# Perceiver layer on one core: the second pair's context loaded ahead of later weights, and Wq and Wk turned ahead of the small parameters

## What was changed

SyncE waits for the normalised first pair and loads the second pair's context right behind proj, ahead of wo_x, wv and all that follows; the loop over the pairs starts at 2, and the empty slots of pair 1 are issued in front of it. TensorE runs 10 calls of the warm-up product instead of 20, turns Wq and Wk without waiting for the small parameters, and turns rows_in after the absorbed weights. VectorE normalises the first pair before rows_t is there, and copies rows_t behind absorbed_low. The counts on bank 7 follow.

```diff
@@ block.sync
                 sp.dma_start(proj_diag[part, part], wts["proj"]).then_inc(proj_loaded, 16)
+
+            sp.wait_ge(z_in_ready, 1)
+            sp.dma_start(ctx_in[:], ctx_v[1]).then_inc(ctx_loaded, 16)
             sp.dma_start(wo_x[:], wts["Wo"].rearrange("(c p) n -> p c n", p=P)).then_inc(weights_loaded, 16)
...
             sp.wait_ge(empty_ready, 3)
             empty_slots(0)
-            with sp.Fori(1, NG) as g:
+            empty_slots(1)
+            with sp.Fori(2, NG) as g:
                 sp.wait_ge(z_in_ready, g)
                 sp.dma_start(ctx_in[:], ctx_v[g]).then_inc(ctx_loaded, 16)
                 empty_slots(g)
@@ block.tensor
             pe.wait_ge(consts_ready, 2)
-            for _ in range(20):
+            for _ in range(10):
                 mm(ps[7][:, 0:P], ident[:], ident[:], start=True, stop=True)
-            pe.wait_ge(small_loaded, 16 * NSMALL)
-            nc.tensor.transpose(ps[7][:, 0:rows_in.shape[0]], rows_in[:], ident[0:rows_in.shape[0], 0:rows_in.shape[0]])\
-                .then_inc(bank_filled[7], 1)
             pe.wait_ge(raw_x_loaded, 16 * 2)
-            pe.wait_ge(bank_drained[7], 1)
             for name in ("Wq", "Wk"):
                 for half in range(2):
                     turn_weights(name, half)
             for bank in (0, 1, 2, 7):
-                pe.wait_ge(bank_drained[bank], 2 if bank == 7 else 1)
+                pe.wait_ge(bank_drained[bank], 1)
             for group in range(2):
                 absorb(group)
+            pe.wait_ge(small_loaded, 16 * NSMALL)
             for bank in (0, 1, 2, 7):
-                pe.wait_ge(bank_drained[bank], 3 if bank == 7 else 2)
+                pe.wait_ge(bank_drained[bank], 2)
+            nc.tensor.transpose(ps[7][:, 0:rows_in.shape[0]], rows_in[:], ident[0:rows_in.shape[0], 0:rows_in.shape[0]])\
+                .then_inc(bank_filled[7], 1)
@@ block.scalar
-                    absorbed_high(group, par, 3 if (group, par) == (1, 1) else 2)
+                    absorbed_high(group, par, 2)
@@ block.vector
             in_stats(Pair(0, 0))
-            dve.wait_ge(bank_filled[7], 1)
-            V.tensor_copy(rows_t[:], ps[7][:, 0:rows_in.shape[0]]).then_inc(bank_drained[7], 1)
-            dve.wait_ge(bank_drained[7], 1)
-            dve.sem_inc(rows_ready, 1)
             in_normalise(Pair(0, 0))
             weights_turned("Wq", 1, 1)
-            weights_turned("Wk", 1, 2)
+            weights_turned("Wk", 1, 1)
             for group in range(2):
                 for par in range(2):
                     absorbed_low(group, par, 2 * group + par + 1)
+            dve.wait_ge(bank_filled[7], 3)
+            V.tensor_copy(rows_t[:], ps[7][:, 0:rows_in.shape[0]]).then_inc(bank_drained[7], 1)
+            dve.wait_ge(bank_drained[7], 3)
+            dve.sem_inc(rows_ready, 1)
             dve.wait_ge(consts_ready, 2)
             steps(dve, even, odd)
```

## The program it belongs to

```python
x = x + xattn(layernorm(x), ctx)        # LN of latents and context, 16 heads of 64, clip(+-11), softmax, @ Wo + bo
x = x + linattn(layernorm(x))           # LN, phi(h@wq), phi(h@wk) with phi = elu(. @ proj) + 1, causal, @ wo; then LN, gelu FFN
x = x + moe(layernorm(x))               # top 1 of 8 experts: relu(x@w1[e]+b1[e])@w2[e]+b2[e]
```

## Baseline

| | |
|---|---|
| median of 3 runs | 555.46 us |
| profiled execution, its own time / its span | 555.22 / 553.4 us |
| PE busy, share of the span | 516.6 us, 93% |
| DVE busy | 393.7 us, 71% |
| ACT busy | 334.9 us, 61% |
| chain that ended last | PE 82%, DVE 6%, SPq 4%, DMA 2%, issue 2%, ACT 2% |
| granted clock, slices 1 to 4 of 40 (13.8 us each) | 0.9, 0.7, 0.7, 0.9 |
| DMA, slices 1 and 2 | 237 and 319 GB/s |

### One profiled run, no edit

How to read it: one execution, slowest core, us unless ns; L and a number is a source line. 1 busy time by engine, 2 the same in 40 slices (tenths; PEclk the granted TensorE clock), 3 DMA queues, 4 the chain that set the end, 5 groups by cost and what they waited for, 6 DMA issues and landing times.

```text
span 553.4 us, 17296 instructions
## 1 busy us (share of the span) xinstructions
PE 516.6 (93%) x6108; PEld 458.7 (83%) x6108; DVE 393.7 (71%) x1319; ACT 334.9 (61%) x633; POOL 130.6 (24%) x210
## 2 busy tenths in 40 slices
PE   6578899999999999999999999999999899888995
PEld 5566677898989898989898898889898788778994
DVE  2255766876787778778877887697758778764763
ACT  1426547746975787489648775867595593204662
POOL 5100211212131212121211211121301123542544
PEclk9779999999999999999999999999999999888998
DMA  7912302202030202022002200220001503313430
GB/s 237 319 47 83 92 1 87 88 2 87 2 89 3 87 16 72 0 86 68 17 0 86 86 0 5 80 86 3 1 1 38 157 12 116 125 59 90 106 91 15
DMA packets 37486, 36.54 MB, mean 66 GB/s; under 512 B 2514, under 2 KB 33545, under 8 KB 37432
## 3 DMA queue, kind: packets, MB, share of 16 engines
q1 hardware_dynamic: 35712, 32.49, 20.2%
q0 software_dynamic: 1632, 3.30, 2.1%
q10 hardware_dynamic: 88, 0.03, 0.0%
HBM read 15.81 MB, written 20.46 MB: 66 GB/s over the span
## 4 chain that ended last, share of the span: by engine, by line
PE 82%; DVE 6%; SPq 4%; DMA 2%; issue 2%; ACT 2%; POOL 1%; POOLq 0%; DVEq 0%
PE bank L559 14%; PE bank L561 12%; PE bank L560 12%; PE bank L628 10%; PE bank L610 6%; PE bank L619 5%; PE bank L910 4%; PE bank L917 3%; PE bank L682 3%; PE bank L666 3%; PE bank L700 3%; PE bank L693 2%; PE bank L553 2%; DMA ctx_in<-in_ctx_dram 1%; SPq L421 1%
## 5 line engine op out<-in xcount | busy, mean ns | idle before, releaser
L1000 ACT ACTIVATE t_hi<-bank 128x512 fp32r<-128x512 f32 x64 | 37.7, 598 | 57.0 <-PE bank L561 55.8
L1295 DVE SCALAR_TENSOR_TENSOR qk_t<-bank,l_parts 128x512 f32<-128x512 f32 x64 | 43.6, 687 | 21.7 <-ACT l_parts L1035 21.1
L1288 DVE TENSOR_TENSOR t_lo<-bank,t_hi 128x512 fp32r<-128x512 f32 x64 | 43.1, 689 | 20.7 <-ACT t_hi L1000 19.7
L1304 DVE TENSOR_SCALAR clipped<-bank 128x512 f32<-128x512 f32 x64 | 43.8, 685 | 16.2 <-PE bank L561 15.8
L989 ACT ACTIVATE x_parts<-bank 128x512 f32<-128x512 f32 x64 | 37.2, 593 | 25.4 <-PE bank L561 25.4
L1031 ACT ACTIVATE l_parts<-bank 128x512 f32<-128x512 f32 x64 | 38.1, 595 | 17.8 <-PE bank L561 16.0
L559 PE MATMUL bank<-lat_hi,absorbed_lo 128*128 128x256 f32 x128 | 41.2, 322 | 6.8 <-DVE t_lo L1288 4.6
L610 PE MATMUL bank<-x_parts 128*64 128x65 f32 x1024 | 43.7, 227 | 2.6 <-DVE o_x L1322 2.5
L610 PEld LDWEIGHTS bank<-x_parts 128*64 128x64 f32 x1024 | 35.0, 137 | 11.6 <-DVE o_x L1322 3.5
L1035 ACT ACTIVATE l_parts<-l_parts 128x512 f32<-128x512 f32 x64 | 40.4, 631 | 2.0
L1025 ACT ACTIVATE x_parts<-clipped 128x512 f32<-128x512 f32 x64 | 39.4, 626 | 3.5 <-DVE clipped L1304 3.4
(11 more groups left out here) (216 smaller groups left out, 1469.3 us busy)
## 6 DMA issues: line engine op xcount, KB each, us to landing
slots_dram<-empty_record SPq DMA_DIRECT2D x16, 1028.0 KB, 6.0
ctx_in<-in_ctx_dram SPq DMA_DIRECT2D x16, 128.0 KB, 2.2
qk_t<-in_L_ffn_w_dram SPq DMA_DIRECT2D x1, 2048.0 KB, 12.2
l_parts<-slots_dram SPq DMA_DIRECT2D x23, 64.5 KB, 2.0
o_l<-slots_dram SPq DMA_DIRECT2D x23, 64.0 KB
records<-in_x_dram SPq DMA_DIRECT2D x1, 896.0 KB, 9.6
qk_t<-in_L_xattn_Wq_dram SPq DMA_DIRECT2D x1, 512.0 KB, 6.8
qk_t<-in_L_xattn_Wkv_dram SPq DMA_DIRECT2D x1, 512.0 KB, 8.5
```

The source lines that it names most:

```text
L1288: V.tensor_tensor(t_lo[:, 2 * k:2 * k + 2, :], bank[:].rearrange("p (m t) -> p m t", m=2), t_hi[:, 2 * k:2 * k + 2, :].bitcast(F32), ALU.s ...
L1295: V.scalar_tensor_tensor(out=qk_t[:, 2 * k:2 * k + 2, :].rearrange("p a b -> p (a b)"), in0=bank[:], scalar=0.0, in1=phi_exp[:, k % 2, :], ...
L1304: V.tensor_scalar(clipped[:, n % 2, :], bank[:], -CLIP / SCALE, CLIP / SCALE, ALU.max, ALU.min).then_inc(drained, 1)
```

## On the chip

The edit saved 1.1% of the run time.

| | before | after |
|---|---|---|
| median, us (runs) | 555.24 (4) | 548.22 (4) |
| lowest to highest, us | 552.84 to 555.97 | 545.49 to 549.70 |
| profiled execution, its time / span, us | 555.22 / 553.4 | 545.49 / 543.8 |
| mean granted clock of the profiled execution | 0.974 | 0.986 |
| PE busy, us | 516.6 | 509.3 |

The ratio is 0.9886, with a 95% interval of 0.9857 to 0.9914: 6.3 us less (4.8 to 7.9), 7.0 us by the medians.

A forecast was written before the change was run, and what follows sets the result against it. The prediction took the chain of waits as 82% TensorE, with the head held by the second context's late load. Its sum, 3.8 + 1.0 - 0.2 - 0.6 = 4.0 us off 555.46, gave 551.5 us, range 549.2 to 554.6.

The forecast's parts named there:

- The gap of 3.8 us: Step 0, TensorE before t 2: idle 3.81 us behind the late second context; loading it earlier closes this, 3.8 us less.
- Carried to the end: Whole span: the chain of waits is 82% TensorE, so time given up in the head should be carried to the end.
- The clock, put at -0.6 us: Head: low clock may fall earlier, costing up to 2 us, or return earlier, giving about 1 us; nearly cancelling, 0.6 us lost.
- The loss from the shorter warm-up, put at up to 2 us: Before 11.3 us TensorE idles some 2 us; an earlier clock fall costs up to 2 us in turning and absorbing.
- Turning 1.0 us earlier, rows 0.2 us later: Head: weights turned from 11.4 instead of 12.45 us, 1 us less; moved rows transpose adds about 0.2 us before the latents.

## Review

### Why the prediction was right in direction and too small

The forecast was 551.5 us, 4.0 us less, range 549.2 to 554.6. Measured were 548.22 us against 555.24, ratio 0.9886 (0.9857 to 0.9914), which lies below the range; the kernel after once more, on another chip, gave 0.9891.

**Main cause of the outcome.** The second pair's context is loaded 10 us earlier (issued at 10.57 in place of 20.93 us), so VectorE does not wait 7.9 us for it in step 0 and the 3.8 us gap of TensorE is gone, with the stretch at 1.2 GHz that followed it. With this load moved alone the kernel took 548.6 us against 553.5, ratio 0.9907; with the earlier turning and the shorter warm-up alone, the load left where it was, 553.9 us, ratio 1.0006.

**The gap of 3.8 us: right.** The forecast read it off TensorE's idle time before the product that waits for the second context. In two profiled executions with the clock low equally long, one with the early load alone and one with the wait but the gap filled with unused products, the spans differ by 3.5 us and the first power of x1 (a GpSimd instruction at the end of the first pair's cross-attention) by 3.4 us, and the medians by 3.9 us.

**Carried to the end: right.** The first power of x1 moved from 64.1 to 55.5 us, the last from 438.1 to 429.5 us, 8.6 us both.

**The clock, put at -0.6 us: this is the step that failed.** The forecast set a loss of up to 2 us by the shorter warm-up against about 1 us from the gap's end and took them as nearly cancelling. In the profiled execution of before, TensorE had 0.19 us of work from 27 to 31 us, and the clock was then at 0.50 until 36.8 us, through almost six microseconds of full work. In the five profiled executions in which the gap was closed or filled that stretch was not there. Filling it with ten calls of a product that nothing reads, the wait left in place, brought the first power of x1 from 64.1 to 61.1 us (3.0 us) and the median down by 1.1 us (ratio 0.9980, 0.9961 to 0.9999), which is no more than the kernel before differed from itself (1.0021). Over the head of the profiled pair, before against after, 3.2 us are put down to the clock by difference: the first product with proj_diag (the weight loaded just ahead of the moved load) came 8.6 us earlier, of which 1.6 us is the turning and 3.8 us the gap. In the timed runs the early load alone gave 5.1 us (3.6 to 6.6), 1.3 us more than the gap. So the clock gave a gain, some 1 us by the timed runs and 3 us by the profiled ones, where the forecast put a loss of 0.6 us; its exact size in the timed runs stays open, but of the 2.3 us by which the forecast was short (6.3 against 4.0) this term is the larger part. The row at 0.50 was in the forecast's own evidence; it was not asked what TensorE did just before it fell. The Trainium skill, "TensorE: Matmul & The Clock Gate", section "What's actually happening", says that the throttled state is the default and that activity releases it. By this rule a gap can cost its own length and a slow stretch behind it, and the traces agree for the gap of 3.8 us (0.50 from 31 to 35 us with it, 1.00 with the filler). They don't for the gap of 2.4 us with the earlier turning alone: there the clock rose at about 29.5 us, while TensorE was idle, and was 1.00 behind the gap.

**The loss from the shorter warm-up, put at up to 2 us: seen once.** With the earlier turning alone, the profiled execution had the clock at 0.58 from 12 to 14.5 us, behind 2.26 us without work, and turning Wq and Wk took 3.01 us. In both profiled executions of after, behind 1.3 us without work, it took 1.97 us. With 20 warm-up calls put back into the kernel after it took 548.5 us, not distinguishable from 548.2.

**Turning 1.0 us earlier, rows 0.2 us later: nearly.** The turning moved by 1.57 us, since Wk landed at 10.9 us and not at 11.3. From the start of turning to the latents it was 7.45 us before and 7.43 us after, so the moved transpose of the small parameters cost nothing. In the profiled executions the first power of x1 comes 2.2 us earlier in the kernel after than with the early load alone (55.5 against 57.7), part of it by a shorter low stretch. In the timed runs this is not resolved: 0.9886 and 0.9891 for the whole change, 0.9907 for the load alone, with a kernel against itself at 1.0021.

**The two profiled executions are not typical ones.** Of 21 executions of before on one chip, 8 had a mean granted clock of 0.975 or less (median 554.67 us), 2 had 0.977 and 11 had 0.980 to 0.983 (553.22 us); the profiled one had 0.974. The profiled one of after had 0.986, as three of its ten had, and was the fastest. So the 9.6 us between the two profiled spans overstates the change, which is 6 to 7 us in the timed runs. That the slower executions of before are those with the second low stretch is not shown: with the earlier turning alone an execution at 0.980 had as much low clock in the head (13.6 us) as the one of before at 0.974.

### What to carry to other kernels

In a queue that is full of weights, put a small load that a later step's first instruction needs ahead of the large ones that come into use later; look for it as a wait of an in-order engine on a DMA that was issued late. Here it was also slow: 128 KB took 8.0 us to land when issued behind the weights at 20.93 us, 4.8 us at 10.57 us and 2.2 us at 13.77 us (with the load moved alone). A gap of TensorE in a stretch of dense work should be priced at its length plus what a low clock behind it costs, where rows at 0.50 follow the idle stretch: here some 3.4 us, and up to 3.0 us in a profiled execution. A preparation that ends earlier gives nothing while another load gates the same consumer, so test the parts of such a change one by one. Look where in an execution the clock was low before explaining a time by its mean clock.

### What the runs showed of the hardware that was not expected

- The clock did not follow TensorE's work at once. In the kernel before it was low until 36.8 us although TensorE had been fully busy since 31 us. An idle time of 2.4 to 2.6 us ahead of the turned latents was followed by a low clock from about 20 us, until 26.6 us before and until 23.8 us after. With the earlier turning alone it rose at about 29.5 us, while TensorE had been idle since 28.8 us.
- Profiled executions of one program can agree closely: two of before, taken at different times, agree in span (553.4 us) and in the first power of x1 (64.1 us), and two of after in 543.8 and 55.5 us, while the 17 timed executions of before beside the second pair of profiles spread from 551.98 to 555.26 us, at mean clocks of 0.974 to 0.984. How the low stretches fall in the drain differs as well: from 470 us to the end the mean was 0.91 in the kernel before and 0.95 with the earlier turning alone.
- Unused work can be a gain: ten calls of a product of the identity in the gap, 2.5 us of TensorE time, mostly at the higher clock, brought the first power of x1 3.0 us forward. In the median it was 1.1 us, within what a kernel differed from itself.
